# Four fused graph layers on one core: how the edge counts are made

## The diff under test

The edges are sorted on chip by their source into 8 buckets of 64 sources, each bucket padded to whole chunks of 128 edges, so that 75 chunks hold them all. Places in the order come from prefix sums by matmul; 68 routing matmuls of 152 columns carry two fields of every edge to its place. Then three rounds count: in each, a chunk has one stationary key one-hot (128 x 128: 64 sources by two types) and one moving destination one-hot (128 x 512, made once and kept for all rounds), and one matmul adds their product into the bank of the chunk's bucket, whose number TensorE reads from memory into a register. In the first round every fifth destination one-hot is made on GpSimd, the others on VectorE. The bank reads of the third round, the masks and the flag move into the first products of the graph layers, and the weights and features of the first layer are loaded while the counting goes on.

```diff
+BUCKETS = 8
+CHUNKS = CH + BUCKETS - 1
+CW = CHUNKS + 1
+ROUTE_PIECES = 4
+KEY_PIECES = 5
+SMALL_BYTES = 8640
+KEY_PIECE = CHUNKS // KEY_PIECES
+ACT_BANKS = 5
...
-            for group, (begin, end) in enumerate(spans):
-                pair = group // per_pair
-                lo = begin - CH * pair
-                with dve.Fori(0, (end - begin) // 2) as i:
-                    for half in range(2):
-                        if group:
-                            dve.wait_ge(hot_used, i * 2 + (spans[group - 1][0] + half + 1))
-                        one_hot(pair, i * 2 + (lo + half), i * 2 + half)
-                if group:
-                    round_group(group - 1)
...
+            nc.vector.tensor_tensor(in_bucket[:], bucket_up[:].unsqueeze(1).to_broadcast([P, BUCKETS, CH]),
+                                    bucket_f[:].unsqueeze(2).to_broadcast([P, BUCKETS, CH]), ALU.is_equal).then_inc(bucket_ready, 1)
...
+            def hot(out, row, pairs, columns, width, op=ALU.is_equal):
+                return nc.vector.tensor_tensor(out.rearrange("p c (s w) -> p c s w", w=2), row_pairs(row, columns, width),
+                                               column_pairs(pairs, columns, width), op)
+            wide_piece = CH // ROUTE_PIECES
+            for i in range(ROUTE_PIECES):
+                part = slice(i * wide_piece, (i + 1) * wide_piece)
+                later(hot(slot_hot[:, part], neg_node[:, 0:P], slot_of[:, part], wide_piece, P))
+                step(hot(chunk_hot[:, part], pos[:, 0:CW], chunk_of[:, part], wide_piece, CW))
+                chunks = chunk_hot[:, part].rearrange("p c (s w) -> p c s w", w=2)
+                for a, field in enumerate((dst_field, src_field)):
+                    ins = nc.vector.tensor_tensor(fields_hot[:, part, a].rearrange("p c (s w) -> p c s w", w=2), chunks,
+                                                  column_pairs(field[:, part], wide_piece, CW), ALU.mult)
+                ins.then_inc(route_ready, 1)
...
+            def first_hot(i):
+                part = slice(i * KEY_PIECE, (i + 1) * KEY_PIECE)
+                hot(key_first[:, part], pos[:, 0:P], key_pair3[:, part], KEY_PIECE, P).then_inc(first_keys, 1)
+
+            def second_hot(i):
+                part = slice(i * KEY_PIECE, (i + 1) * KEY_PIECE)
+                hot(key_second[:, part, 0:64], pos[:, P:192], key_pair3[:, part], KEY_PIECE, 64)
+                hot(key_second[:, part, 64:P], pos[:, 0:64], key_pair4[:, part], KEY_PIECE, 64).then_inc(second_keys, 1)
+
+            def third_hot(i):
+                part = slice(i * KEY_PIECE, (i + 1) * KEY_PIECE)
+                hot(key_first[:, part], pos[:, 64:192], key_pair4[:, part], KEY_PIECE, P).then_inc(third_keys, 1)
+
+            def read_banks(i):
+                dve.wait_ge(counted, i + 1)
+                for b in range(ACT_BANKS, BUCKETS):
+                    nc.vector.tensor_copy(tally[i][:, b], ps[:, b]).then_inc(dve_read, 1)
...
+            first_hot(0)
+            for i in range(KEY_PIECES):
+                for c in range(i * KEY_PIECE, (i + 1) * KEY_PIECE):
+                    if c % 5 != 4:
+                        nc.vector.tensor_scalar(dst_hot[:, c], neg_node[:], neg_dst[:, c:c + 1], None, ALU.is_equal).then_inc(dst_ready, 1)
+                if i + 1 < KEY_PIECES:
+                    first_hot(i + 1)
...
+            second_hot(0)
+            read_banks(0)
+            for i in range(1, KEY_PIECES):
+                second_hot(i)
...
+            for i in range(KEY_PIECES):
+                third_hot(i)
...
+            for c in range(4, CHUNKS, 5):
+                nc.gpsimd.tensor_scalar(dst_hot[:, c], neg_node[:], neg_dst[:, c:c + 1], None, ALU.is_equal).then_inc(fifth_ready, 1)
...
+            for i in range(2):
+                act.wait_ge(counted, i + 1)
+                for b in range(ACT_BANKS):
+                    copy(tally[i][:, b], ps[:, b]).then_inc(act_read, 1)
...
-                def chunk(index, start, stop):
-                    pe.wait_ge(hot_ready, index + (begin + 1))
-                    for m in range(NB):
-                        mm = nc.tensor.matmul(ps[:, bank, m], src_hot[:, bass.ds(index + lo, 1), m * P:(m + 1) * P],
-                                              dst_hot[:, bass.ds(index, 1)], start=start, stop=stop, skip_group_check=True)
-                    mm.then_inc(hot_used, 1)
...
+            half = BUCKETS // 2 * CH
+            pe.wait_ge(bucket_ready, 1)
+            for a in range(2):
+                nc.tensor.matmul(ps[:, a, 0:half], before_h[:], in_bucket[:, 4 * a:4 * (a + 1)], start=True, stop=False,
+                                 skip_group_check=True)
+            for k in range(BUCKETS):
+                mm = nc.tensor.matmul(sums[:, k], in_bucket[:, k], ones_h[:, 0:2], start=True, stop=True)
+            mm.then_inc(sums_done, 1)
+            pe.wait_ge(sums_copied, 1)
+            for k in range(BUCKETS):
+                nc.tensor.matmul(prefix[:, k // 4, k % 4], column_sums[0:CH, k:k + 1].to_broadcast([CH, P]), before_h[0:CH, 0:CH],
+                                 start=False, stop=k % 4 == 3, skip_group_check=True)
+            nc.tensor.matmul(totals, ones_h[0:CH + 1], column_sums[0:CH + 1], start=True, stop=True).then_inc(prefix_done, 1)
...
+            def route(i):
+                pe.wait_ge(route_ready, i + 1)
+                for c in range(i * CH // ROUTE_PIECES, (i + 1) * CH // ROUTE_PIECES):
+                    mm = nc.tensor.matmul(sorted_fields, slot_hot[:, c], fields_hot[:, c], start=(c == 0), stop=(c == CH - 1),
+                                          skip_group_check=True)
+                if i == ROUTE_PIECES - 1:
+                    mm.then_inc(routed, 1)
...
+            def load_banks(first):
+                count = min(8, CHUNKS - first)
+                _, values = nc.values_load_multi_w_load_instructions(
+                    bank_i[0:1, first:first + count], engines=[mybir.EngineType.PE], min_val=0, max_val=BUCKETS - 1,
+                    skip_runtime_bounds_check_because="a count of seven comparisons")
+                return values
...
+            def clear(b):
+                nc.tensor.matmul(ps[:, b], zeros_h[0:1], neg_node[0:1], start=True, stop=True)
+            def count_round(keys, keys_ready, with_dst):
+                values, following = load_banks(0), None
+                for c in range(CHUNKS):
+                    if c % 8 == 0 and c:
+                        values = following
+                    if c % KEY_PIECE == 0:
+                        pe.wait_ge(keys_ready, c // KEY_PIECE + 1)
+                    if with_dst and c % 5 == 4:
+                        pe.wait_ge(fifth_ready, c // 5 + 1)
+                    elif with_dst:
+                        pe.wait_ge(dst_ready, c - c // 5 + 1)
+                    mm = nc.tensor.matmul(ps[:, bass.ds(values[c % 8], 1)], keys[:, c], dst_hot[:, c], start=False, stop=c == CHUNKS - 1,
+                                          skip_group_check=True)
+                    if c % 8 == 3 and c - 3 + 8 < CHUNKS:
+                        following = load_banks(c - 3 + 8)
+                mm.then_inc(counted, 1)
+
+            for b in range(BUCKETS):
+                if b == 4:
+                    pe.wait_ge(wkq_lo, 1)
+                if b != 3:
+                    clear(b)
+            pe.wait_ge(decoded, 1)
+            clear(3)
+            count_round(key_first, first_keys, True)
+            for i in range(2):
+                for b in range(BUCKETS):
+                    if b < ACT_BANKS:
+                        pe.wait_ge(act_read, i * ACT_BANKS + b + 1)
+                    else:
+                        pe.wait_ge(dve_read, i * (BUCKETS - ACT_BANKS) + b - ACT_BANKS + 1)
+                    clear(b)
+                if i == 0:
+                    count_round(key_second, second_keys, False)
+                else:
+                    count_round(key_first, third_keys, False)
...
+            def turn_masks(m):
+
+                for b in range(BUCKETS):
+                    mm = nc.tensor.transpose(ps[:, 4 + m].bitcast(BF16)[:, b * P:(b + 1) * P], has_first[:, b, m * P:(m + 1) * P], ident_b[:])
+                mm.then_inc(mask_turned, 1)
...
+            def turn_last_masks(m):
+
+                pe.wait_ge((mask_act, mask_dve)[m // 2], 1)
+                for b in range(BUCKETS):
+                    column = m % 2 * N + b * 64
+                    mm = nc.tensor.transpose(ps[:, 4 + m // 2].bitcast(BF16)[:, column:column + 64],
+                                             has_second[0:64, b, m * P:(m + 1) * P], ident_b[0:64, 0:64])
+                mm.then_inc(mask_turned, 1)
...
+            dve.wait_ge(counted, 3)
+            for f in range(2, 4):
+                copy(tally[:, 4 + f], count_ps[:, 4 + f]).then_inc(middle_read, 1)
+            for m in range(NB):
+                copy(tally[:, m], count_ps[:, m]).then_inc(first_read, 1)
...
```

(123 more changed lines are left out.)

486 lines of the change are left out of this document (235 added, 251 removed).

## What the kernel has to compute

```python
# 512 nodes, 768 features, 8704 edges (src, dst) with two edge types
# x -> GAT (8 heads, then 1) -> relational GAT, 3 types (4 heads, then 1)
#   -> 3 relational GCN convolutions, 4 types -> 2 GCN convolutions,
#   with a residual and a norm around each block. The edges enter only here:
e = leaky_relu(alpha_s[src] + alpha_d[dst]); m = segment_max(e, dst)
e = exp(e - m[dst]); out = segment_sum(h[src] * e / segment_sum(e, dst)[dst], dst)   # attention
deg = zeros(n).at[dst].add(etype == r)                                               # RGCN
out += segment_sum((x @ W[r])[src] * where(etype == r, 1 / max(deg[dst], 1), 0), dst)
```

## Where the time went without the edit

| | before |
|---|---|
| time, median of 3 runs (lowest to highest) | 1819.23 us (1818.22 to 1822.06) |
| span of the profiled execution | 1818.6 us |
| busy over the span: PE, DVE, ACT, POOL | 97%, 66%, 38%, 41% |
| busy from 25 to 75 us: PE, DVE, POOL | 49.95, 49.00, 18.78 us of 50 |
| busy from 75 to 125 us: PE, DVE, POOL | 50.00, 50.00, 35.12 us of 50 |
| busy from 175 to 200 us: PE, DVE, POOL | 22.20, 16.65, 14.62 us of 25 |
| granted clock of TensorE from 0 to 200 us | 1.00 |
| busy from 230 to 245 us: PE, DVE, ACT, POOL | 15.00, 9.27, 4.18, 5.93 us of 15 |

### Profiler output for the unedited kernel

One profiled execution on the slowest core, in us unless ns is written; L12 is line 12 of the kernel. 1 busy time (PEld: TensorE's weight loads), 2 busy tenths in 40 slices (PEclk: granted clock), 3 DMA queues, 4 the chain that ended last, 5 costly groups with the idle time before them and its releaser, 6 DMA issues. The chain is left out here.

```text
span 1818.6 us, 26145 instructions
## 1 busy us (share of the span) xinstructions
PE 1761.3 (97%) x8849; PEld 1474.9 (81%) x8851; DVE 1198.2 (66%) x2259; ACT 697.5 (38%) x1105; POOL 745.7 (41%) x622
## 2 busy tenths in 40 slices
PE   8999899999999999998999899999999999999998
PEld 3444696999999998877986699987888888899977
DVE  9999666887887877666858846675324222434656
ACT  0112635444344344333366644333225223423231
POOL 1556441423424424211677775522244334334321
PEclk9999999999999999998999999899999999999999
DMA  1000641322313224122310032312222222222331
GB/s 21 1 23 35 246 165 52 96 61 88 92 57 96 82 67 147 53 70 84 121 57 1 1 107 76 96 58 65 76 90 79 76 90 90 79 85 91 99 128 53
DMA packets 54205, 143.22 MB, mean 79 GB/s; under 512 B 13780, under 2 KB 13908, under 8 KB 53076
## 3 DMA queue, kind: packets, MB, share of 16 engines
q1 hardware_dynamic: 47332, 108.48, 19.3%
q10 hardware_dynamic: 6768, 33.30, 5.2%
HBM read 129.18 MB, written 12.58 MB: 78 GB/s over the span
## 5 line engine op out<-in xcount | busy, mean ns | idle before, releaser
L779 POOL TENSOR_TENSOR w_pair<-early,w_pair 128x384 fp32r<-128x384 f32 x468 | 490.9, 1086 | 816.5 <-ACT w_pair L1498 816.4
L864 PE MATMUL ps<-w_pair,cols_x 128*128 128x384 f32 x2088 | 375.5, 336 | 0.6 <-DVE al_part L1920 0.6
L864 PEld LDWEIGHTS ps<-w_pair,cols_x 128*128 128x128 f32 x2088 | 362.0, 188 | 6.2 <-issue 3.4
L864 PE MATMUL ps<-w_pair,wide 128*128 128x384 f32 x1872 | 333.0, 337 | 4.7 <-DVE wide L1911 3.1
L864 PEld LDWEIGHTS ps<-w_pair,wide 128*128 128x128 f32 x1872 | 326.7, 189 | 10.3 <-DVE wide L1911 5.0
L1498 ACT ACTIVATE w_pair<-early 128x768 fp32r<-128x768 f32 x234 | 182.0, 838 | 313.7 <-PE ps L864 144.7
L1435 PE MATMUL ps<-wide,w_pair 128*128 128x512 f32 x972 | 227.3, 392 | 3.1 <-DVE wide L1911 3.1
L1435 PEld LDWEIGHTS ps<-wide,w_pair 128*128 128x128 f32 x972 | 181.1, 188 | 43.2 <-DVE wide L1911 5.5
L436 PE MATMUL count_ps<-early,src_hot 128*128 (+1 forms) x814 | 178.8, 382 | 8.0 <-DVE early L356 7.8
L436 PEld LDWEIGHTS count_ps<-early,src_hot 128*128 (+1 forms) x816 | 80.1, 98 | 106.2 <-issue 9.1
L356 DVE TENSOR_SCALAR early<-node_f,edge_f,weight 128x512 f16 x204 | 148.0, 775 | 0.0
(11 more groups left out here) (276 smaller groups left out, 2345.2 us busy)
## 6 DMA issues: line engine op xcount, KB each, us to landing
early<-weights SPq DMA_DIRECT2D x240, 384.0 KB, 3.1
edge_mask<-counts ACTq DMA_DIRECT2D x13, 512.0 KB, 3.3
multi<-attn ACTq DMA_DIRECT2D x8, 768.0 KB, 4.4
kept<-early ACTq DMA_DIRECT2D x3, 1536.0 KB, 6.1
counts<-out SPq DMA_DIRECT2D x7, 512.0 KB, 2.6
multi<-kept ACTq DMA_DIRECT2D x2, 1536.0 KB, 6.5
edge_mask<-masks ACTq DMA_DIRECT2D x5, 512.0 KB, 3.5
last_raw<-weights SPq DMA_DIRECT2D x6, 384.0 KB, 6.1
```

The source lines that it names most:

```text
L779: return nc.gpsimd.tensor_tensor(dst, whole, high.bitcast(F32), ALU.subtract)
L864: mm = nc.tensor.matmul(ps[:, m, 0:HW], left[:, a, k, m * P:(m + 1) * P], w_pair[:, slot_of[0], b, k, :], start=(k == 0 and a + b == 0), s ...
```

## Expected

TensorE was taken to bound the stage before the first product: 13 + 23 + 29 + 50 + 6 = 121 us in place of 216, 95 less; moved mask work returns 6 to 10, net 86, giving 1733 us (1705 to 1772).

## Timing with the edit

Faster: a run takes 4.1% less time than it did.

| | before | after |
|---|---|---|
| time, median (lowest to highest), 4 runs each | 1820.57 us (1818.22 to 1822.06) | 1744.67 us (1739.31 to 1752.06) |
| ratio after/before | | 0.9585, 95% interval 0.9558 to 0.9612 |
| span of the profiled execution | 1818.6 us | 1737.5 us |
| first product of the graph layers starts at | 216.10 us | 118.91 us |

The kernel became 75.9 us faster by the medians; the profiled execution was the quickest of its four, and its span is 81.1 us shorter. The changed kernel, timed once more beside the experiments, took 1743.36 us (5 runs, 1739.23 to 1746.11), so 1743 to 1745 us is its time.

What follows compares the result with a forecast made beforehand.

Steps and rivals of the forecast that it cites:

- Main cause: Before the first product, three rounds of 75 matmuls replace 816 on a full TensorE; 121 us in place of 216.
- the way to the first product: After the counting rounds, 6 us up to the first product of the graph layers.
- Sorting: Before counting: 13 us for setup, prefix sums and places, 20 us for routing one-hots and fields, 3 us for last routing and decoding.
- First round: First counting round waits for its makers: 60 one-hots and 5 key pieces, about 29 us; GpSimd's fifteen, 22 us, hide beside.
- Rounds two and three: Later counting rounds: 17 us of matmuls, about 5 us for bank numbers, 3 us for reading banks; 25 us each.
- strongest way to the other side: Register-addressed banks block TensorE at each counting matmul, 0.7 us each, 157 us instead of 65; with other slow terms about 1840 us.
- Given back later: On full TensorE behind the first product, moved mask work, 64 small transposes and waits for readers, costs 6 to 10 us.

## Review

### Why the prediction was right in direction and range, and where its sum was off

**Main cause, right.** The time fell from 1820.6 to 1744.7 us because each chunk of sorted edges needs one matmul per round in place of four. TensorE was full with 816 matmuls of 512 columns; now it has 225, and the first product of the graph layers starts at 118.9 us in place of 216.1. The forecast was 121 us for that point and 1733 us (1705 to 1772) for the whole. That the 121 us came so close is in part luck: the first round took 5.1 us more than its term, sorting 4.2 us, rounds two and three 2.5 us and the way to the first product 0.5 us less.

**Sorting, right.** Forecast 13 us until every edge has its place and 23 us for routing and decoding; measured 12.1 and 19.7 us. The prediction took 20 us for the routing one-hots and fields, between the 32 us of the 32-bit rate and half of that; they took 15.0. In 16-bit they pass at about double the 32-bit rate: 2176 elements in 1.29 us against 512 in 0.68 us. The Trainium skill, "VectorE: DVE Perf Modes", section "The perf-mode tier table (the rule you actually need)", gives two-input operations twice the rate in bf16. The trace agrees, for f16 too (2.2 times by the element).

**First round, mis-sized.** The prediction let GpSimd's 15 one-hots "hide beside" VectorE's 60 and took 29 us; it was 34.1 us. They don't hide. While GpSimd works, VectorE's one-hots take up to 0.78 us in place of 0.34, and VectorE is busy 26.2 us with 60 of them, against 20.1 us with all 75 when GpSimd makes none. With all 75 on VectorE the round took 27.1 us and ended 7.6 us sooner, and the kernel took 1736.9 us in place of 1743.4; with 25 on GpSimd it took 1750.9. With the stores moved (below) the same edit brought 8.1 us, 1728.4 to 1720.3. So the part of the change that moves work to GpSimd costs 7 to 8 us. The term came no further out because a second size was off the other way: VectorE alone starts a one-hot every 0.27 us, not every 0.34. The price taken for GpSimd's, 1.46 us from a 32-bit operation with two inputs, was near: 1.59 us in the median, 1.80 in the mean. The Trainium skill, "SBUF — State Buffer", section "Who interferes with whom", says that `tensor_scalar` in a two-port mode and GpSimd exclude each other and that the later one is blocked for the whole instruction. No run here shows the mode that the one-hots ran in. The trace agrees that the two collide, but not with a block for the whole instruction: GpSimd's took 1.59 us, and VectorE got some three done in that time.

**Rounds two and three, right for a wrong reason.** Forecast 50 us, of them 10 for bank numbers, a term that no row gave; measured 47.5 us. That the sum fits is luck. With constant banks (the counts are wrong, the work is the same) the two rounds took 45.2 us in place of 47.5 and the kernel 1741.3 us, 2.0 us less than 1743.4 and within the spread; at full clock its matmuls came no faster. So bank numbers cost at most some 2 us and not 10. The rest went to the reads and clears of the banks and to the clock: after the banks' reads the granted clock was 0.50 to 0.55 for some 5 us in each round. Matmuls of zeros with all 128 rows in place of one, issued twice, to clear the banks kept it at 1.00 and started the first product 2.5 us sooner; alone they didn't shorten the kernel (1744.5 us). The prediction's strongest way to the other side, that bank numbers in registers block TensorE at each matmul (it took 0.7 us, which no row gave either), is ruled out: at full clock a window of 5 us counts 25 matmuls, with registers and with constants.

**Given back later, the term that was mis-sized.** The prediction took 6 to 10 us for mask work that the change moves behind the first product. Up to the first denominators, some 90 us behind that product, 21.0 us had been given back (24.1 in a second trace). The mask work itself was priced rightly: with the stores of masks and counts out of the way of the weights 6.0 us were given back, 5.3 of them in the stretch with the masks (64 transposes and a wait of 1.35 us; 36.8 us against 31.5 before). What the prediction left out was the order in a queue. SyncE's queue waited for VectorE's last count before it issued the weights of the fifth pass, TensorE stood 9.9 us, and the clock was at 0.50 for the 10 us around the end of that stall. With only that wait and store put behind the weights the kernel took 1730.8 us, 12.6 less; with the mask stores behind their weights too, 1728.4. The full diff shows the wait in front of `load_pass(4)`; the prediction counted what TensorE, VectorE and ScalarE had to do, and not what the queue had to wait for.

**Open.** Between about 560 and 1146 us the changed kernel gained 4.9 us in code that is the same in both; the granted clock over that part was 0.98 against 0.97 before. Why it was granted more there wasn't tried. In a second trace of the same kernel the gain was 2.6 us, and over all the variants, whose code is the same in this part, the stretch took 583.0 to 586.3 us, against 588.0 in the one trace of the kernel before. The price of the 64 transposes alone wasn't measured by a run.

Put together, all one-hots on VectorE, the fourth count's store and the mask stores behind the weights, and the clears of 128 rows issued twice gave 1717.8 us. Without the clears it was 1721.6; 1.4 of those 3.8 us were won by the first denominators, and where the rest comes from isn't shown.

### What to carry to other kernels

When a change puts a wait for computed data into a queue that also loads weights, ask what is issued behind it: here one store held up a load by 17 us, and its move was worth more than any tuning of the counting. A second engine relieves the first only if the two don't slow each other: compare single durations (340 against 692 to 780 ns) before sharing, and its busy time for what is left to it with its busy time for the whole (26.2 us for 60 against 20.1 us for 75). Time gained in one stage may be given back at the next wait, so look for the first instruction after the stage that both kernels have, and follow the lead from there.

### What the runs showed of the hardware that had not been expected

VectorE's 16-bit one-hot of 512 columns takes 0.34 us alone, one starting every 0.27 us, and up to 0.78 us while GpSimd makes its own. GpSimd's take 1.59 us beside VectorE's and 1.56 us when VectorE makes none. TensorE's granted clock fell to 0.50 after clears from a single row between bank reads, though PE was busy for 3.9 of 5 us; with clears of 128 rows, issued twice, it stayed at 1.00 (4.3 of 5 us busy, then 3.6). The two parts of that edit, more rows and more clears, weren't tried apart. Reading bank numbers into registers, eight at a time ahead of their matmuls, cost at most some 2 us, in the third round, and no time per matmul at full clock.
